# Graph kernel on one core: x gathers of every fourth group in set-up, sort rows loaded in ScalarE's queue, totals ahead of variances

**Profiler page.** The page is one execution under the profiler, slowest core; times in us unless marked ns, Lnnn a source line. Parts: engine busy times, 40 slices in busy tenths (PEclk is TensorE's granted clock), DMA queues, the critical chain, the costliest instruction groups (busy, mean ns, idle before and its releaser), DMA issues.

```text
span 4626.0 us, 59009 instructions
## 1 busy us (share of the span) xinstructions
PE 2810.9 (61%) x9670; PEld 1593.6 (34%) x9670; DVE 3594.6 (78%) x10233; ACT 976.6 (21%) x2539; POOL 3202.0 (69%) x2936
## 2 busy tenths in 40 slices
PE   5777777777777760000017777785777775777766
PEld 5544444444444440000003333352333332333322
DVE  7788888888888886555028888797888865888878
ACT  2222222322222321222001111173000022000002
POOL 4477777777777774777778888356777733777770
PEclk9655555555555555555557777797878787878879
DMA  8300000000000003332111111142000023000025
GB/s 264 108 13 13 13 13 13 13 13 13 13 13 13 13 13 117 116 119 71 35 31 24 24 24 24 29 131 77 12 12 12 12 86 141 12 12 12 12 60 167
DMA packets 194907, 221.07 MB, mean 48 GB/s; under 512 B 111661, under 2 KB 169916, under 8 KB 194874
## 3 DMA queue, kind: packets, MB, share of 16 engines
q1 hardware_dynamic: 107290, 173.91, 11.6%
q0 software_dynamic: 87584, 46.82, 7.1%
HBM read 114.29 MB, written 106.23 MB: 48 GB/s over the span
## 4 chain that ended last, share of the span: by engine, by line
POOL 25%; issue 16%; DMA 8%; DVE 7%; PE 3%; ACT 2%; DVEq 1%; SPq 0%; POOLq 0%; ACTq 0%
POOL xg L787 19%; POOL by_dst L775 5%; DMA edge_rows<-by_dst 3%; PE psum L1307 3%; DMA edge_rows<-in_edge_attr_dram 2%; DMA x<-arena 1%; DVE small L1731 1%; ACT arena L959 1%; DMA by_dst<-edge_rows,at_four 1%; DVE small L1750 1%; POOL xg L794 1%; ACT at_four L1066 0%; DVE arena L1676 0%; DVE arena L1698 0%; DVE xs L1867 0%
## 5 line engine op out<-in xcount | busy, mean ns | idle before, releaser
L1245 PE MATMUL psum<-arena 128*128 128x256 f32 (+1 forms) x2928 | 1214.3, 546 | 1147.5 <-DVE arena L1856 1140.9
L787 POOL DMA_INDIRECT xg<-x,at_four x1173 | 1233.2, 1051 | 352.6 <-issue 315.8
L1245 PEld LDWEIGHTS psum<-arena 128*128 128x128 f32 x2928 | 570.8, 244 | 1792.4 <-DVE arena L1856 1789.5
L1854 DVE TENSOR_SCALAR arena<-row_no,keys 128x128 f32<-128x128 f32 x1464 | 418.8, 286 | 431.6 <-ACT arena L1077 216.0
L1856 DVE SCALAR_TENSOR_TENSOR arena<-attr,keys,arena 128x256 f32 (+1 forms) x1464 | 712.7, 487 | 2.6
L1867 DVE TENSOR_TENSOR xs<-xs,psum 128x256 f32 x1470 | 605.6, 412 | 1.7 <-DVE xs L1867 1.1
L775 POOL DMA_INDIRECT by_dst<-edge_rows,at_four x391 | 441.3, 1129 | 185.8 <-issue 111.5
L699 POOL DMA_INDIRECT xg<-in_x_dram,dst_at x391 | 403.6, 1032 | 151.5 <-issue 130.6
L1169 PE MATMUL psum<-w_b,arena 32*128 32x160 f32 x784 | 349.6, 547 | 0.0
L1167 PE MATMUL psum<-w_a,arena 128*128 128x160 f32 x784 | 335.8, 532 | 1.4 <-ACT arena L899 1.4
L699 POOL DMA_INDIRECT st<-state_even,src_at x196 | 200.4, 1023 | 141.4 <-DMA state_odd<-arena 80.2
(11 more groups left out here) (216 smaller groups left out, 4795.4 us busy)
## 6 DMA issues: line engine op xcount, KB each, us to landing
x<-arena SPq DMA_DIRECT2D x48, 768.0 KB, 3.5
xg<-x,at_four POOLq DMA_INDIRECT x1173
state_even<-arena SPq DMA_DIRECT2D x16, 840.0 KB, 4.4
state_odd<-arena SPq DMA_DIRECT2D x16, 840.0 KB, 6.1
arena<-state_even SPq DMA_DIRECT2D x16, 840.0 KB, 4.3
arena<-state_odd SPq DMA_DIRECT2D x16, 840.0 KB, 6.5
arena<-x SPq DMA_DIRECT2D x16, 768.0 KB, 5.2
x_plain<-arena SPq DMA_DIRECT2D x16, 768.0 KB, 3.2
```

Of the source, the lines that this page charges most:

```text
L787: nc.gpsimd.indirect_dma_start(xg[m][:, t, :], None, xt[l], bass.IndirectOffsetOnAxis(at_four[m][:, t:t + 1], 0), bounds_check=bound[NT - ...
L1245: nc.tensor.matmul(bank(b, HB * w), picked[b], spread_flat[b][:, 0:HB * w], start=True, stop=True).then_inc(step_out, 1)
L1854: v.tensor_scalar(picked[b], row_no[:, :], keys[:, ds(t, 1), 1], None, ALU.is_equal)
```

**Starting point.**

| what | value |
| --- | --- |
| time, median of 3 runs | 4638.66 us (4625.13 to 4642.46) |
| the profiled execution's own time | 4628.17 us |
| its span | 4626.0 us |
| busy: TensorE / VectorE / ScalarE / GpSimd | 2810.9 / 3594.6 / 976.6 / 3202.0 us |
| the same as a share of the span | 61% / 78% / 21% / 69% |
| first edge stage (states gather to last scatter) | about 155 to 1745 us |
| rows scattered to `by_dst`, first to last start | 1783.7 to 2371.1 us |

**Computes.**

```python
# layer 0: spline convolution with attention, softmax over the edges of a row (here row = src, col = dst)
msg = sum over 4 knots s of basis[e, s] * (x @ weight[k])[col]
alpha = leaky_relu(x_root[row] @ att[:32] + msg @ att[32:], 0.2)
ex = exp(alpha - segment_max(alpha, row)[row])
att = ex / (segment_sum(ex, row)[row] + 1e-16)
x = layernorm(x + segment_sum(msg * att, row) + x @ root_weight + bias)
# layer 1: each of the five GINE layers starts from the same x, so only the last one (its eps, W1, ...) is seen
agg = segment_sum(relu(x[src] + edge_attr_32), dst)
x = layernorm(x + relu(W2 @ relu(W1 @ ((1 + eps) * x + agg) + b1) + b2))
# layer 2: mean of x[src] over the edges into a node;  layer 3: sum of (x * cj)[src], times ci
x = layernorm(x + segment_sum(x[src], dst) / max(deg, 1))
x = layernorm(x + segment_sum((x * cj)[src], dst) * ci)
```

**Patch.** Three edits. First, the x rows of every fourth group (m = 3) of the first 22 quads are gathered in set-up, into a region `early_x` of the scratch memory; in the loop GpSimd gathers the x rows of the other three groups, three transfers to a slot instead of four, into four buffers (the groups of the last slots as before). Second, the rows for the sort are loaded by ScalarE's queue, beside the copies of their keys, into eight buffers instead of four. Third, in the third and fourth node stage VectorE's total of a chunk stands ahead of the variance of the chunk before.

```diff
@@ -110,8 +110,8 @@
     STEP_UNROLL = 8
     assert NSTEPS % STEP_UNROLL == 0 and BLOCKS + 1 <= P and G == 4
     QUADS = NG // 4
-    SORT_AHEAD = CHUNKS + 1
-    assert NG % 4 == 2 and SORT_AHEAD < QUADS
+    EARLY = QUADS - 2
+    assert NG % 8 == 2 and CHUNKS + 1 < QUADS
     def dram(name, rows, width):
         return nc.dram_tensor(name, (rows, width), F32).ap()
...
@@ -229,7 +229,8 @@
         running = cut([TILES])
         bucket16 = cut([TILES // 2]).bitcast(BF16)
         equal16 = cut([TILES // 2]).bitcast(BF16)
-        assert e0_top <= ARENA - 4 * STEP * D
+        early_x = cut([EARLY, G, D], e0_top)
+        assert e0_top + EARLY * G * D <= ARENA - 6 * STEP * D
         sent = cut([TILES, AW], 0)
         spread = [cut([HB, AW]) for _ in range(4)]
         spread_flat = [t.rearrange("p c w -> p (c w)") for t in spread]
...
@@ -360,27 +364,59 @@
         def groups(eng, body):
-            body(0, 0)
-            body(0, 1)
-            with eng.Fori(1, NG // 2 - 2) as i:
-                body(i, 0)
-                body(i, 1)
-            for i in (NG // 2 - 2, NG // 2 - 1):
-                body(i, 0)
-                body(i, 1)
-
-        def quads(eng, body, first=0):
-
-            for i in range(first, first + 1):
+            def four(j):
                 for m in range(4):
-                    body(i, m)
-            with eng.Fori(first + 1, QUADS - 1) as i:
+                    body(2 * j + m // 2, m % 2, m)
+
+            four(0)
+            with eng.Fori(1, EARLY) as j:
+                four(j)
+            for j in range(EARLY, QUADS):
+                four(j)
+            body(NG // 2 - 1, 0, 0)
+            body(NG // 2 - 1, 1, 1)
+
+        def is_early(j, m):
+
+            return m == 3 and not (isinstance(j, int) and j >= EARLY)
+
+        def uses_before(j, m):
+
+            return j - (EARLY if m == 3 else 0)
+
+        def is_final(j, m):
+
+            return isinstance(j, int) and 4 * j + m == NG - 1
+
+        def quads(eng, body):
+
+            for m in range(4):
+                body(0, m)
+            with eng.Fori(1, QUADS - 1) as i:
                 for m in range(4):
                     body(i, m)
             for i in (QUADS - 1, QUADS):
                 for m in range(4 if i < QUADS else 2):
                     body(i, m)
+        def octets(eng, body, chunks_too=False):
+
+            if not chunks_too:
+                with eng.Fori(0, HALF) as i:
+                    for s in range(2):
+                        for m in range(4):
+                            body(i, s, m)
+                for m in range(4):
+                    body(HALF, 0, m)
+            for m in range(4):
+                body(HALF, 1, m)
+            with eng.Fori(HALF + 1, QUADS // 2) as i:
+                for s in range(2):
+                    for m in range(4):
+                        body(i, s, m)
+            for m in range(2):
+                body(QUADS // 2, 0, m)
+
         def quad_last(i, m, ahead):
             return isinstance(i, int) and 4 * i + m + ahead >= NG
...
@@ -570,20 +610,6 @@
             store_init(HALF, 0, TAIL)
             load_mlp()
-            def load_edge_rows(i, m):
-
-                wait(sp, rows_sent[m], quad_moved(0, i, m))
-                if quad_last(i, m, 1):
-                    left = G - 1 - UNUSED
-                    sp.dma_start(edge_rows[m][:, 0:left, 0:D], edge_attr_32[0:MAIN * P, :].rearrange(
-                        "(p t) w -> p t w", p=P)[:, MAIN - left:MAIN, :]).then_inc(rows_in[m], 16)
-                    sp.dma_start(edge_rows[m][0:REST, left, 0:D], edge_attr_32[MAIN * P:E, :]).then_inc(rows_in[m], 16)
-                    return
-                sp.dma_start(edge_rows[m][:, :, 0:D],
-                             edge_attr_32[0:MAIN * P, :].rearrange("(p t) w -> p (t w)", p=P)[
-                                 :, ds((4 * i + m) * (G * D), G * D)].rearrange("p (t w) -> p t w", w=D)
-                             ).then_inc(rows_in[m], 16)
-
             def load_by_dst(i, m):
                 if not (isinstance(i, int) and i == 0):
...
@@ -630,33 +656,22 @@
             def nodes(l):
                 load = load_nodes(l)
-                def edges_too(i, s):
-                    if l == 0:
-                        for m in range(4):
-                            load_edge_rows(2 * i + s, m)
-
                 for i in range(2):
                     for s in range(2):
                         load(i, s, CH)
-                if l == 0:
-                    for m in range(4):
-                        load_edge_rows(0, m)
                 with sp.Fori(2, HALF) as i:
                     for s in range(2):
                         load(i, s, CH)
-                        edges_too(i - 2 + s, 1 - s)
                         store_nodes(l, i - 2, s, CH)
                 load(HALF, 0, TAIL)
                 for i in (HALF - 2, HALF - 1):
                     for s in range(2):
-                        edges_too(i + s, 1 - s)
                         store_nodes(l, i, s, CH)
                 store_nodes(l, HALF, 0, TAIL)
             after_states(sp)
             nodes(0)
-            quads(sp, load_edge_rows, first=CHUNKS + 1)
             sp.wait_ge(factors_cleared, 1)
             for v, to in ((node_vec1, cj), (node_vec1_n2, ci)):
...
@@ -738,45 +753,63 @@
                 pool.sem_inc(hats_ready, 1)
-            def gather_x(i, k):
-                gather(i, k, xg[k], xt[0], dst_at[k], x_got[k])
+            def gather_x(j, m, some=range(G)):
+
+                pool.wait_ge(dst_rows_at[m], uses_before(j, m) + 1)
+                wait(pool, z_ready, 0 if isinstance(j, int) and uses_before(j, m) == 0 else 4 * j + m - 3)
+                pool.sem_inc(pool_turns, 1)
+                for t in some:
+                    if not (is_final(j, m) and t >= G - UNUSED):
+                        nc.gpsimd.indirect_dma_start(xg[m][:, t, :], None, xt[0],
+                                                     bass.IndirectOffsetOnAxis(at_four[m][:, t:t + 1], 0),
+                                                     bounds_check=bound[N - 1], oob_is_err=True).then_inc(x_got[m], 16)
+
+            SLOTS = (((0, (0, 1, 2)),), ((0, (3,)), (1, (0, 1))), ((1, (2, 3)), (2, (0,))), ((2, (1, 2, 3)),))
             def send_states(i, k):
                 pool.wait_ge(st_ready, 2 * i + k + 1)
                 pool.wait_ge(first_ready, 2 * i + k + 1)
                 scatter(i, k, state[k], first_at[k], st_new[k], st_sent[k])
-            def body0(i, k):
+            def body0(i, k, m):
                 pool.wait_ge(rows_at, 2 * i + k + 1)
                 wait(pool, st_sent[k], transferred(0, i, k))
                 gather(i, k, st[k], state[k], src_at[k], st_got[k])
                 if not (isinstance(i, int) and 2 * i + k == 0):
                     send_states(i - 1 + k, 1 - k)
-                for ahead in (2, 3) if isinstance(i, int) and 2 * i + k == 0 else (3,):
-                    if not is_last(i, k, ahead):
-                        pool.wait_ge(dst_rows_at, 2 * i + k + ahead + 1)
-                        pool.wait_ge(z_ready, 2 * i + k + ahead - 1)
-                        gather_x(i + (k + ahead) // 2, (k + ahead) % 2)
-
-            for k in range(2):
-                pool.wait_ge(dst_rows_at, k + 1)
-                gather_x(0, k)
+                j = i // 2
+                if isinstance(j, int) and j >= EARLY:
+                    if not is_last(i, k, 3):
+                        gather_x(j + (m + 3) // 4, (m + 3) % 4)
+                else:
+                    for next_m, some in SLOTS[m]:
+                        gather_x(j + 1, next_m, some)
+
+            for m in range(3):
+                gather_x(0, m)
             knot_weights()
+            for j in range(EARLY):
+                for t in range(G):
+                    g = 4 * j + 3
+                    nc.gpsimd.indirect_dma_start(early_x[:, j, t, :], None, xt[0],
+                                                 bass.IndirectOffsetOnAxis(dst_row[:, g * G + t:g * G + t + 1], 0),
+                                                 bounds_check=bound[N - 1], oob_is_err=True).then_inc(early_got, 16)
             after_initial(pool)
             groups(pool, body0)
             send_states(NG // 2 - 1, 1)
-            def send_row(i, m):
-                pool.wait_ge(rows_in[m], rows_loaded(i, m))
-                pool.wait_ge(row_keys_at[m], i + 1)
+            def send_row(i, s, m):
+                r = 4 * s + m
+                pool.wait_ge(rows_in[r], 16 * (i + 1) + 16 * octet_last(i, s, m))
+                pool.wait_ge(row_keys_at[r], i + 1)
                 pool.sem_inc(pool_turns, 1)
-                for t in quad_tiles(i, m):
-                    nc.gpsimd.indirect_dma_start(by_dst, bass.IndirectOffsetOnAxis(at_four[m][:, t:t + 1], 0),
-                                                 edge_rows[m][:, t, :], None, bounds_check=bound[P * TILES - 1],
```

(111 more changed lines are left out.)

**Outcome.** The kernel now needs 3.1% less time.

The changed kernel takes 4495.25 us (median of 4 runs, 4489.11 to 4495.83) against 4638.9 us before (4 runs, 4625.13 to 4642.46): a ratio of 0.9691, 95% interval 0.9675 to 0.9708, or 144 us less.

A forecast was written before the change was run, and what follows sets the result against it. GpSimd's issue of indirect transfers was taken to bound the first edge stage, with VectorE close behind. The gains 82 + 36 + 30 + 5 = 153 us took 4638.7 to 4486 us, 8 in 10 between 4450 and 4535.

The forecast's parts named there:

- The loop: First edge stage: 88 x gathers moved to set-up save 112 us, less a 38 us later start, plus 8 us: net 82 us.
- The sort: While rows are sorted: another queue, eight buffers and earlier staging remove half of GpSimd's 73.1 us wait for rows: 36 us.
- The third node stage: Total ahead of variance lets the halves overlap; a chunk falls from 10.25 to 8.4 us, limited by TensorE: 30 us.
- The rival: First edge stage: VectorE's wait moves to the states, groups stay 16.2 us, time 4669 us; slower by over 0.5%: chance 0.02.
- The fourth node stage: Last stage: it already runs near VectorE's work, so the new order of total and variance gains only 5 us.

**Why the prediction was right, and where it missed.**

The forecast was 4486 us, between 4450 and 4535 us, and 4495.25 us came out. Its frame held: three edits in three separate stretches, whose gains add. That the sum came within 9 us is partly luck. The loop gave 38 us less than forecast, the sort 14 us and the third node stage 6 us more, and 11 us more lie between the medians (144 us less) and the profiled executions (132 us less), which no stretch explains. The main cause of the 144 us is that GpSimd's issue of indirect transfers bounds the first half of the program, and that the change uses GpSimd's idle time there: it fills 80 us in set-up with gathers of x, and takes away most of 74 us of waits for rows in the sort. These gave 44 us (a loop shorter by 87 us that starts 43 us later) and 50 us of the 132 us between the two profiled spans. The third part, 36 us, comes from VectorE and TensorE overlapping in the third node stage. Each edit alone gave 51, 64 and 40 us by the medians.

- **The loop, a gain of 82 us forecast, 44 us measured: the term that missed.** The prediction took 88 issues at 1.35 us out of the loop, allowed 7 us for jitter, and took off a start 38 us later, less 8 us for x rows that are already there. Measured, the loop lost 87.4 us, not 112, and began 43.2 us later. The loop has 92 issues fewer (1165 to 1073, the third group's x rows went to set-up too), 124 us, and about 20 us of other waits vanished, 12.7 us of them one wait at the loop's start; but each of the 1073 others costs 1.399 us in place of 1.346, which takes back 57 us: 124 + 20 - 57 = 87 us. The failed step is that an issue keeps its 1.35 us in a more crowded loop. The cause is shown for the scan's part: with VectorE's ranking of the edges taken out of the loop the same 1073 issues ran 27.5 us faster (one run), 1.370 us each, and of the 19.4 us in 1000 us by which the issues' time beyond the shortest of their kind fell, 17.5 us had been lost inside the scan. The multiply's part, 22 us in 1000, rests on the timeline alone.
- **Why they got longer only now.** Before, VectorE waited about 1.6 us in each group for the last x rows to land. The landing set the multiply's start 2.67 us behind the last x issue, and GpSimd's second issue behind that one began at 2.63 us, just ahead of the multiply, where it was not held; the scan too held almost nothing. Together 4 us in 1000 were lost there, counted beyond the shortest issue of each kind. With x rows there ahead of time VectorE mostly does not wait, starts the multiply by its own work, and issues begin inside it and inside the scan: 39.5 us in 1000 were lost. Of the multiplies without a wait for x 36 of 41 held an issue, of those with one 4 of 24. It is the alignment that counts, and not the wait as such: with only 56 gathers moved, the later part of the first edge stage is straight-line code, there the multiply begins 2.49 us behind the last x issue, and 24 of 25 issues were held at 1.407 us an issue, though VectorE waited for x. Whether the number of issues also matters is open. The Trainium skill, SBUF — State Buffer, section Who interferes with whom, says that a VectorE instruction with two SBUF inputs contends with a GpSimd instruction that reads SBUF, and that issue order decides who blocks. By that rule, the trace agrees in one half: held issues end 0.88 to 0.89 us behind the multiply and 0.81 to 0.85 us behind the scan wherever they began in it, and issues that begin with the multiply or before it are not held. That VectorE is blocked where the issue came first, it does not show: a multiply that began up to 0.16 us behind an issue of 1.01 us still took 0.83 us.
- **The rival, that VectorE's wait would move to the states and a group stay at 16.2 us,** did not come true: 11 issues of 1.398 us are 15.4 us a group. VectorE does wait for states a little (15.4 us between 400 and 1000 us), but GpSimd, which bounds the loop, is idle for no more than its usual 0.3 us between issues.
- **The sort, 36 us forecast, 50 us measured.** The reason was right and the share too small: the waits for rows fell from 74 to 13 us, not by half. Of these 61 us the stretch keeps 50: 7 us are the usual pauses of 0.3 us between issues, which the profile had counted as waits, and the 391 issues took 4 us more. The forecast named three means, another queue, eight buffers and earlier staging. The eight buffers were not needed: with four, loaded by ScalarE's queue at the new places, the stretch took 576.3 us, with eight 575.4 us, against 627.3 us before. In SyncE's queue the first rows were issued 33 us after the last states scatter, behind the loads of the node tables, in ScalarE's 10 us after it. Queue and earlier staging have no runs apart.
- **The third node stage, 30 us forecast, 36 us measured.** The overlap is right, the new limit is not: the prediction named TensorE at 8.4 us a chunk; it is VectorE, 91% busy, at 7.9 us. TensorE's busy time per chunk went from 7.0 to 6.1 us there (89.25 us in 130 and 84.21 us in 110), while its granted clock, in the mean of the window, went from 0.83 to 0.94 of the full 2.4 GHz.
- **The fourth node stage, 5 us forecast, 4.6 us measured:** luck as far as is known. Kernels that keep the old order of total and variance took 155.6 to 163.7 us there, those with the new order 157.5 and 158.2 us, so no gain is shown. The edge stage in front of it took 4.1 us more in the whole change. It took 556 to 557 us in the kernels with 88 early gathers and 551 to 553 us in the others, so this cost, which the forecast did not have, comes with the early gathers; why is open.

**What to carry to other kernels.**

Work moved into an engine's idle time pays by the idle time that it fills, and here the room was larger than the 80 us of the gap itself, as the wait for the first group's states behind it was filled too: with 56 gathers moved in place of 88, 13 to 28 us of the gain were lost. When two engines run close together, taking away one's wait also shifts its instructions against the other's: look in the timeline at what each issue will then meet, and price an issue by the crowded loop and not by the quiet one. Unrolling counts as such a shift: in straight-line code VectorE answered a landing about 0.2 us sooner, and the next issue fell inside the multiply. A load that another engine waits for belongs in a queue where no loads that must themselves wait stand ahead of it; try that before buying more buffers.

**What the runs showed of the hardware.**

An indirect transfer's issue on GpSimd takes about 1.0 us, but up to 1.66 us if it begins inside VectorE's multiply of two SBUF operands (128x640) and up to 1.49 us inside the scan (128x392) of the changed kernel. Between 400 and 1400 us every issue that began 0.05 us or more into the multiply was held (40), and none that began ahead of it or up to 0.04 us into it. In the scan those that began 0.39 to 0.45 us into it were held, while an issue that began 0.8 us or more into it took 1.05 us at most. In VectorE's compare for equal keys (128x512, bf16 from f32), four in a row, one issue a group began, always 0.48 to 0.72 us into the first, and took 1.24 to 1.30 us, where the shortest of its kind takes 0.98 us. Reductions, and multiplies with one operand in PSUM, held none. The same 12 issues a group cost 1.346 us each in a loop and 1.407 us in straight-line code, where VectorE's multiply stood 0.2 us earlier against them.
